# A batch's period cut from 88 to 72 schedule slots, with the normalisations on ScalarE and the exps-by-values products in whole 512-column blocks

### Which function is being tuned?

```python
h = _layernorm(x) * (1 + ca) + sa
# linear attention, 16 heads of 8, causal, no softmax, rotary q and k
q, k, v = rope(silu(h @ Wq)), rope(silu(h @ Wk)), h @ Wv
out = tril(q @ k.T) @ v                      # per head
out = _layernorm(out * sigmoid(h @ Wg1 @ Wg2)) * ln_w + ln_b
x = x + ga * (out @ Wo)
h = _layernorm(x) * (1 + cb) + sb
# softmax attention, 16 heads of 8, 512 x 512 scores each, not causal
n = _layernorm(h) * ln1_w + ln1_b
h = h + (softmax(q @ k.T / sqrt(8)) @ v) @ w_proj    # q, k, v from n @ w_qkv
# top-1 of 8 experts, 128 -> 512 -> 128 with gelu
h = h + expert_mlp(_layernorm(h) * ln2_w + ln2_b)
x = x + gb * h
```

### Which lines change?

The constants place every stage anew: the period is 72 slots, the exps lag the maxima by 25 slots and the values by 10, and each engine's list takes the exps of two batches in one pass (`both`). The normalising multiply of all five layer norms moves from VectorE to ScalarE, as scale and bias, with the bias made by one more small GpSimd operation. The second half of the rotary step moves from VectorE to GpSimd, one bf16 part of the query and key split from GpSimd to ScalarE, and the copies of h and x1 from ScalarE to DMA through two more buffers. The maximum is subtracted in two bf16 parts in place of three. The product of exps and values takes 512 columns of a head in one matmul in place of two of 256. The stages of the linear attention now all lie in `inputs` of their batch.

```diff
-DVE_STEPS = 80
-
-
-
-LAG_S2 = 16 + 8
-LAG_PV = 12
+DVE_STEPS = 71
+
+
+
+LAG_S2 = 25
+LAG_PV = 10
 EXP_RING = 4
-SHIFT = 18
-Y_AT = LAG_S2 + LAG_PV + 17
-
-
-HEAD = 12
-FIRST_HEAD = 28
-
-P_AT, PROJ_AT, LN2_AT, T2_AT, LOGITS_AT, ROUTE_AT, COUNT_AT = 14, 16, 18, 25, 27, 28, 32
-VALUES_AT = 19
-CARRY_AT = 33
-LN_SLOTS = 4
-
-CHUNK_AT, UNIT_AT, ATTEND_AT = (85, 93, 14, 22), (0, 3), (94, 15, 23, 31)
-LN_ATTN_AT, T_ATTN_AT, OUT_AT, X1_AT, LN_X1_AT, LN_H_AT, T_H_AT = 34, 40, 42, 43, 45, 53, 59
-
-KEY_AT = (61, 62)
-
-LN_X_AT, T_X_AT, QKV_AT, GATE_AT, ROPE_AT, T_QK_AT = 58, 65, (67, 68, 69, 70), 72, 74, 80
+SHIFT = 19
+Y_AT = (57, 69, 98)
+
+
+PERIOD = 72
+HEAD = 64 + LAG_S2 + LAG_PV - PERIOD
+FIRST_HEAD = 32
+
+P_AT, PROJ_AT, LN2_AT, T2_AT, LOGITS_AT, ROUTE_AT, COUNT_AT = 30, 33, 21, 39, 41, 42, 46
+VALUES_AT = 29
+
+LN_X1_AT, LN_H_AT, T_H_AT, KEY_AT = 29, 37, 44, (47, 48)
+
+LN_X_AT, T_X_AT, QKV_AT, GATE_AT, ROPE_AT, TURN_AT, T_QK_AT = 45, 51, (52, 54, 55, 56), 25, 45, 84, 66
+UNITS_AT, ATTENDS_AT = (71, 73, 75, 77, 79, 81, 82, 85), (78, 82, 83, 87)
+LN_ATTN_AT, T_ATTN_AT, OUT_AT, X1_AT = 89, 96, 98, 108
+NORM_X_AT, NORM_ATTN_AT, NORM_X1_AT, NORM_H_AT, NORM2_AT = 48, 93, 33, 42, 37
+PIECES = 1
+MASK, GATING, TAKING = 1, 1, 1
...
+        def both(i, following, s):
+
+            return [(row, at) for row, at in ((i, s), (following, s - PERIOD)) if row is not None]
...
+            def load_group(g):
+
+                heads = packed.rearrange("a p b n -> a (p b) n")
+                sp.dma_start(k_packed[:, g], heads[0, 2 * g * P:2 * (g + 1) * P, :]
+                             .rearrange("(a p) n -> p a n", p=P)).then_inc(packed_landed[g], 16)
...
+            def send_shift(i, g):
+
+                sp.wait_ge(shiftT_ready, i * HG + g + 1)
+                for j in range(HJ):
+                    r = KR * (j % 2) + SLICES - 2
+                    sp.dma_start(q_pairs[r:r + SLICES * (SHIFT_PARTS - 1) + 1:SLICES, g, j, :],
+                                 shiftT[SHIFT_PARTS * j:SHIFT_PARTS * (j + 1), g % 2, :]).then_inc(shift_landed[g % 2], 16)
+
+            def put_aside():
+
+                sp.dma_start(h_aside[:, :, :], h[:, :, :]).then_inc(set_aside, 16)
+                sp.dma_start(x1_aside[:, :, :], x1[:, :, :]).then_inc(set_aside, 16)
...
+                if has_inputs:
+                    next_x(i + 2)
+                send_shift(i, 1)
                 if has_next:
-                    pack(i + 1, i)
+                    sp.wait_ge(h_ready, i + 2)
+                if has_inputs:
+                    load_mod_cols(i + 2)
+                if has_next:
+                    sp.wait_ge(max_mm, i * NQ + 49)
+                if has_inputs:
+                    load_mod(i + 2)
+                if has_next:
+                    store_parts(i + 1)
+                if has_before:
+                    sp.wait_ge(kept, i)
+                sp.dma_start(h_kept[:, :, :], h_aside[:, :, :]).then_inc(kept_landed, 16)
+                sp.dma_start(x1_kept[:, :, :], x1_aside[:, :, :]).then_inc(kept_landed, 16)
+                if has_next:
+                    sp.wait_ge(parts_stored, (i + 1) * 16 * STORES + 16 * STORES)
+                    load_group(0)
+                send_shift(i, 2)
+                if has_next:
+                    sp.wait_ge(kept_landed, 32 * i + 32)
+                    put_aside()
+                    sp.wait_ge(s2_mm, i * NQ + 32)
+                    load_group(1)
+                if has_before:
+                    sp.wait_ge(scattered, 16 * NT * i)
+                    load_gb(i)
+                send_shift(i, 3)
+                if has_next:
+                    sp.wait_ge(s2_mm, i * NQ + 48)
+                    load_group(2)
+                    sp.wait_ge(s2_mm, i * NQ + 64)
+                    load_group(3)
+                    send_shift(i + 1, 0)
...
+            def rsqrt(ready, done, count, k=0):
 
                 pool.wait_ge(ready, count)
-                nc.gpsimd.tensor_tensor(rstd[:, :], vareps[:, :], minus_half[:, :], ALU.pow).then_inc(done, 1)
+                nc.gpsimd.tensor_tensor(rstd[:, k], vareps[:, k], minus_half[:, :], ALU.pow).then_inc(root_ready, 1)
+                roots[1] += 1
+                pool.wait_ge(root_ready, roots[0] + roots[1])
+                nc.gpsimd.tensor_tensor(offset[:, k], moments[:, k, 0, :], rstd[:, k], ALU.mult).then_inc(done, 1)
+
+            def rotate(row):
+
+                pool.wait_ge(turned, row + 1)
+                pool.wait_ge(crossed, 2 * row + 2)
+                nc.gpsimd.tensor_tensor(rot[:, :, :], rot[:, :, :], tanh_qk[:, :, :], ALU.add).then_inc(rot_ready, 1)
...
-                    pool.wait_ge(rest_ready, row * 2 + part + 1)
+                    pool.wait_ge(second_ready, row * 2 + part + 1)
                     if part == 0 and not is_row(row, 0):
                         pool.wait_ge(parts_stored, row * 16 * STORES)
-                    nc.gpsimd.tensor_tensor(parts[:, part, 1, :], rest[:, part, :],
-                                            const("ones")[:, 0:1].broadcast_to([P, S]), ALU.mult)                        .then_inc(parts_ready, 1)
-                    pool.wait_ge(parts_ready, row * 4 + 2 * part + 1)
...
+            def normalize(src, k, ready, count, signal, dst=norm):
+
+                act.wait_ge(ready, count)
+                for t in range(NT):
+                    last = nc.scalar.activation(dst[:, t, 0:P], src[:, t, :], ACT.Identity, scale=rstd[:, k, t:t + 1],
+                                                bias=offset[:, k, t:t + 1])
+                last.then_inc(signal, 1)
...
+                for part in range(2):
+                    yield KEY_AT[part] + 3
+                    act.wait_ge(rest_ready, row * 2 + part + 1)
+                    nc.scalar.activation(parts[:, part, 1, :], rest[:, part, :], ACT.Identity)\
+                        .then_inc(second_ready, 1)
...
-            def carry(row, has_before):
-
-                yield CARRY_AT
-                if has_before:
-                    act.wait_ge(kept, row)
-                nc.scalar.activation(h_kept[:, :, :], h[:, :, :], ACT.Identity).then_inc(carried, 1)
-                yield CARRY_AT + 2
-                nc.scalar.activation(x1_kept[:, :, :], x1[:, :, :], ACT.Identity).then_inc(carried, 1)
...
-                w, half = n // HJ, n % HJ // (HJ // 2)
+                w, part = n // HJ, n % HJ // (HJ // PIECES)
                 g, t = divmod(w, NT)
-                on = slice(half * S // 2, (half + 1) * S // 2)
+                on = slice(part * S // PIECES, (part + 1) * S // PIECES)
                 pe.wait_ge(exp_ready, i * EXPS + (w + 1) * HJ * EXPS // NQ)
                 if g >= 1 and t == 0:
                     pe.wait_ge(yT_ready, i * HG + g)
                 if n == 0:
                     pe.wait_ge(vones_ready, i + 1)
                     if has_before:
-                        pe.wait_ge(counts_taken, i)
+                        pe.wait_ge(x2_ready, i)
                 for j in range(HJ):
                     last = mm(bank[QR * j:QR * (j + 1), 4, on], vones[:, t, HJ * g + j, :],
-                              exps[:, w % EXP_RING, j, on], start=t == half == 0, stop=t == NT - 1,
+                              exps[:, w % EXP_RING, j, on], start=t == part == 0, stop=t == NT - 1,
                               skip_group_check=True)
-                if half:
+                if part == PIECES - 1:
...
-            def normalize(at, src, rstd_signal, count, signal, dst=norm):
-                dve.wait_ge(rstd_signal, count)
-                for t in range(NT):
-                    if t == 2:
-                        yield at + 1
-                    last = V.tensor_scalar(dst[:, t, 0:P], src[:, t, :], moments[:, 0, t:t + 1], rstd[:, t:t + 1],
-                                           ALU.subtract, ALU.mult)
-                last.then_inc(signal, 1)
...
                 exact = negmax[:, g].rearrange("p j t -> p t j")
                 step(V.tensor_copy(shift[:, g, :, :, 0], exact))
                 settle()
-                step(V.tensor_tensor(shift_rest[:, :, :], exact, shift[:, g, :, :, 0], ALU.subtract))
-                settle()
-                step(V.tensor_copy(shift[:, g, :, :, 1], shift_rest[:, :, :]))
-                settle()
-                V.tensor_tensor(shift[:, g, :, :, 2], shift_rest[:, :, :], shift[:, g, :, :, 1], ALU.subtract)\
+                V.tensor_tensor(shift[:, g, :, :, 1], exact, shift[:, g, :, :, 0], ALU.subtract)\
                     .then_inc(shift_ready, 1)
...
-            def softmax_row(i, following, has_before, has_next, has_ahead, *stages):
+            def softmax_row(i, following, has_before, has_ahead, *stages):
                 stages = [Stage(steps) for steps in stages]
                 for s in range(HEAD, SLOTS):
                     row, a = max_tile(i, following, s)
                     if row is not None:
-                        max_scores(row, a, has_ahead)
```

(168 more changed lines are left out.)

234 lines of the change are left out of this document (100 added, 134 removed).

### Where does the old version spend its time?

One profiled execution on the slowest core, in us unless ns is written; L12 is line 12 of the kernel. 1 busy time (PEld: TensorE's weight loads), 2 busy tenths in 40 slices (PEclk: granted clock), 3 DMA queues, 4 the chain that ended last, 5 costly groups with the idle time before them and its releaser, 6 DMA issues.

```text
span 1013.9 us, 18985 instructions
## 1 busy us (share of the span) xinstructions
PE 814.0 (80%) x6050; PEld 378.2 (37%) x6051; DVE 686.4 (68%) x1812; ACT 452.0 (45%) x866; POOL 285.6 (28%) x285
## 2 busy tenths in 40 slices
PE   4625688897889788978998899889988878935996
PEld 1312242343234323332334233423342232225996
DVE  3444887289848984898579857985798388342443
ACT  2002026814581458145814572457235727704663
POOL 2322202412341134113421332133213111022564
PEclk9767899999999999999999999999999999967998
DMA  4104000310131013101310231023101311065441
GB/s 127 59 18 138 8 2 20 114 34 3 62 112 35 1 60 114 31 1 60 104 41 1 60 100 45 1 60 94 52 1 43 96 52 43 2 213 140 128 127 58
DMA packets 60557, 62.38 MB, mean 62 GB/s; under 512 B 8243, under 2 KB 56136, under 8 KB 60512
## 3 DMA queue, kind: packets, MB, share of 16 engines
q1 hardware_dynamic: 56608, 52.60, 17.6%
q0 software_dynamic: 3328, 8.41, 2.3%
q10 hardware_dynamic: 576, 0.79, 0.3%
HBM read 35.96 MB, written 23.84 MB: 59 GB/s over the span
## 4 chain that ended last, share of the span: by engine, by line
PE 32%; DVE 30%; issue 23%; POOL 8%; ACT 5%; DMA 1%; DVEq 1%; POOLq 0%; SPq 0%; ACTq 0%
DVE negmax L1495 13%; PE bank L902 5%; PE bank L1124 5%; PE bank L1108 4%; PE bank L1081 4%; POOL out L715 4%; PE bank L925 3%; DVE norm L1280 3%; DVE scores_m L1302 3%; DVE stats L1259 3%; PE bank L884 2%; ACT exps L821 2%; PE bank L954 1%; PE bank L930 1%; PE bank L1024 1%
## 5 line engine op out<-in xcount | busy, mean ns | idle before, releaser
L821 ACT ACTIVATE exps<-bank 128x512 f32<-128x512 f32 x512 | 295.8, 597 | 222.9 <-PE bank L1108 219.9
L1495 DVE TENSOR_REDUCE negmax<-bank 128x1 f32<-128x512 f32 x512 | 335.7, 683 | 32.0 <-PE bank L1081 30.9
L1081 PE MATMUL bank<-k_packed,q_pairs 128*128 128x512 bf16 x512 | 198.5, 396 | 76.3 <-DVE negmax L1495 68.2
L1108 PE MATMUL bank<-q_pairs,k_packed 128*128 128x512 bf16 x512 | 188.9, 383 | 5.5 <-ACT exps L821 3.8
L599 POOL TENSOR_TENSOR rstd<-vareps,minus_half 128x4 f32<-128x4 f32 x40 | 40.7, 1019 | 488.1 <-DVE vareps L1273 488.1
L1124 PE MATMUL bank<-exps,vones 128*32 128x256 f32 x2048 | 162.5, 390 | 15.0 <-ACT yT L826 15.0
L1081 PEld LDWEIGHTS bank<-k_packed,q_pairs 128*128 128x128 bf16 x512 | 48.0, 97 | 240.4 <-DVE negmax L1495 196.8
L1302 DVE TENSOR_TENSOR scores_m<-bank,table 128x1024 f32<-128x1024 f32 x64 | 78.1, 1222 | 20.4 <-PE bank L902 19.8
L1124 PEld LDWEIGHTS bank<-exps,vones 128*32 128x32 f32 x2048 | 41.5, 108 | 112.2 <-issue 59.0
L1108 PEld LDWEIGHTS bank<-q_pairs,k_packed 128*128 128x128 bf16 x512 | 50.5, 100 | 77.0 <-ACT exps L821 40.4
L902 PE MATMUL bank<-q_blocks,kT 64*128 64x512 f32 x256 | 74.6, 667 | 4.1 <-POOL q_blocks L607 2.0
(11 more groups left out here) (168 smaller groups left out, 1038.9 us busy)
## 6 DMA issues: line engine op xcount, KB each, us to landing
k_packed<-packed_rows SPq DMA_DIRECT2D x32, 256.0 KB, 2.8
q_pairs<-packed_rows SPq DMA_DIRECT2D x128, 64.0 KB, 2.4
q_blocks<-slots SPq DMA_DIRECT2D x40, 192.5 KB, 2.5
packed_rows<-parts SPq DMA_DIRECT2D x24, 256.0 KB, 2.9
packed_rows<-parts SPq DMA_DIRECT2D x8, 384.0 KB, 2.6
packed_rows<-parts SPq DMA_DIRECT2D x24, 128.0 KB, 2.8
x<-in_x SPq DMA_DIRECT2D x8, 256.0 KB, 8.2
rows<-modulation SPq DMA_DIRECT2D x8, 256.0 KB, 8.1
```

What stands on the lines that cost most here:

```text
L821: nc.scalar.activation(exps[:, w % EXP_RING, j, :], bank[:, 2 + m % 2, :], ACT.Exp, scale=SCALE)\
L1081: mm(bank[:, a % 2, :], tile(q_pairs[:, g, j], t), k_part(g, j), start=True, stop=True)\
L1108: mm(bank[:, 2 + m % 2, :], tile(k_part(g, j), t), q_pairs[:, g, j], start=True, stop=True).then_inc(s2_mm, 1)
L1495: V.tensor_reduce(negmax[:, g, j, t:t + 1], bank[:, a % 2, :], AX, ALU.max, negate=True)\
```

### How fast was the old version?

| | |
|---|---|
| median of 3 runs | 1017.95 us (1015.95 to 1021.41) |
| profiled execution | 1016.16 us, span 1013.9 us, granted TensorE clock 0.945 |
| PE busy (matmul) | 814.0 us, 80% of the span |
| DVE busy | 686.4 us, 68% |
| ACT busy | 452.0 us, 45% |
| POOL busy | 285.6 us, 28% |
| chain that ended last, by engine | PE 32%, DVE 30%, issue 23%, POOL 8%, ACT 5% |

### Faster or slower?

The kernel now needs 4.8% less time.

The changed kernel takes 969.38 us (median of 4 runs, 969.1 to 970.1) against 1018.6 us before; the ratio is 0.9518, 95% interval 0.9491 to 0.9544. It is faster by 49 us, within the range given, and 17 us slower than the predicted 952.

The account below looks back on a forecast made before the run. The prediction took the loop as the bound, with TensorE nearest to full: a period falling from 102.4 to 92 us, over about 6.5 periods, gives 68 us; with a few us for the longer first pass, 952 us, range 912 to 995.

Parts of the forecast that it names:

- 6.5 steady periods: In the batch loop, about 6.5 periods lie in steady state, each 10.4 us shorter, which gives 68 us.
- the longer first pass: The first pass, which now holds a whole linear attention, may cost a few us.
- TensorE 95% busy: In the loop, 64 of 72 slots hold a maximum and an exp, so TensorE should seldom lack work.
- a period of 92 us: TensorE's 87 us of work per period, divided by 0.95, gives 92 us, 10.4 us less than before.
- the 87 that was summed: TensorE's busy time per period: 89.1 us, less an estimated 2 us by the whole blocks.
- VectorE at about 70 us: Per period, from 78.3 us: 20 normalising operations of 0.339 us and one rotation of 1.226 us leave, 8.0 in all.
- the whole blocks: In the product of exps and values, blocks of 512 columns save TensorE an estimated 2 us a period.
- near 57 us: ScalarE per period: 51.2 us plus 20 normalising operations of about 0.30 us, 6 us; far from a limit.
- The way to the other side: One batch's chain can't be passed in fewer slots; slots grow to 1.45 us, about 1030 us; slower by over 0.5%: 0.07.

### Why was the prediction right, and where it missed?

**Main cause.** The kernel became 49 us faster because its period, the time from one batch to the next, fell from 102.4 to 94.9 us, and two parts of the change carry that; undoing either alone gives back over half of the gain. The first is the denser schedule. Before, a 25.6 us stretch held one exp tile with VectorE 91% busy, and a 12.8 us stretch held no maximum with VectorE 36% busy; after, in a whole period read in stretches of 11.8 us, none has fewer than 6 maxima or 6 exp tiles. With 78 slots in place of 72 and nothing else changed, VectorE's and ScalarE's busy time stayed and the kernel took 998.2 us in place of 969.4. That the evener load is what the slots bring is read from these stretches; that run may also pay for stages that meet at other places. The second is the norms on ScalarE, which relieve VectorE where it is full: with the five normalising multiplies back on VectorE the kernel took 997.2 us, and TensorE's wait for the maxima rose from 25.4 to 51.6 us in four periods. With 78 slots and the norms on VectorE it took 1028.2 us, so the two gains add up and neither is the other in disguise. It was then slower than the kernel before, so the rest of the change doesn't make the gain.

**Right: the gain is the period, and some 6.5 of them.** The prediction counted 6.5 steady periods and a few us for the longer first pass. The seven intervals between the copies of the transposed keys, one per batch, shrank from 679.1 to 630.0 us in sum, the first pass grew by 2 us, the part behind the loop by 0.4.

**Missed: TensorE 95% busy, and so a period of 92 us.** With the missing records added TensorE is busy about 86.4 us a period, close to the 87 that was summed, but that is 91% of 94.9 us. The missing 2.9 us times 6.5 periods are 19 us, which is the miss of 17. The step that failed took one engine as full for the whole period. In fact TensorE is full in one part (98% between 391 and 403 us) and VectorE in another (94% between 411 and 449 us), where TensorE falls to 81%, or 84% if the three matmuls that are fewer than its weight loads lack a record. With the maxima over half the columns, which leaves out half of that work, the period fell to 90.4 us and the time to 935.4: VectorE's maxima held more than the gap to 92.

**Left out: TensorE's clock.** TensorE's matmuls are the same in four of these kernels, but their records in four periods take 342.2 us at 78 slots with the norms on VectorE (granted clock 0.95 of full speed), 336.0 at 78 slots (0.97), 330.4 after the change (0.98) and 322.9 with half the maxima (1.00). So the kernels in which TensorE waits more also show a lower clock and longer matmul records, and part of a saving on VectorE shows as shorter records of TensorE: 1.9 us a period beside the 4.5 that half the maxima took off the period. In the kernel after, between 429.8 and 436.1 us, VectorE is busy 99% and TensorE 62%, after 78% in the 6.3 us before, and the granted clock is 0.74, between its two levels of 2.4 and 1.2 GHz. How much of the longer records the clock alone makes, no run separates. These two stretches (columns: start and end, length, busy time of TensorE, its weight loads, VectorE, ScalarE and GpSimd with their counts, granted clock, DMA share, GB/s):

```profile
423.49:429.81 6.32, 4.95 (x32) 2.66 (x34) 6.11 (x22) 5.81 (x13) 2.09 (x3) 1.00 0.03 8
429.81:436.12 6.31, 3.93 (x16) 1.08 (x10) 6.24 (x20) 3.39 (x9) 3.19 (x5) 0.74 0.02 1
```

**Missed: VectorE at about 70 us.** The operations taken away were sized about right: the norms were busy 6.2 us a period, foretold 6.8, and the rotation 1.2; the split of the maxima, left out of that sum, has two operations fewer per group, another 2.1 us. But VectorE went from 79.4 only to 75.0 us. About 3.5 us came back in four tiny operations of the statistics: their groups took 27.0 us in four periods against 12.8, since some of them now run beside a wide GpSimd operation and last until it ends. With GpSimd's two row operations moved out of that place the kernel took 962.5 us, 6.9 less. Another 2 us a period are a matter of counting: records of neighbouring operations overlap, and the engine's busy time counts an overlap once. The groups of VectorE add up to 352.2 us in four periods before and 326.6 after, 25.6 less, where the engine's busy time fell by 17.6.

**Missed, without a price: the whole blocks.** The product of exps and values in blocks of 512 columns was taken to save TensorE 2 us a period, an estimate without a row behind it. By the records it was 3, but with blocks of 256 again the kernel took 964.6 us at an unchanged period of 95.1 us. The record time of these products isn't time that the period waits for; in the last batches the whole blocks even cost 5 us.

**ScalarE.** Foretold near 57 us, measured 56.4, by errors that cancel: a norm took up to 482 ns and not 300, which makes 8.1 us a period for all of them (32.2 us in four periods) in place of 6, but the sum started from 51.2 us, and the four periods before show 49.8. The copies of h and x1 that left (1.2 us) and the bf16 part that came (1.3 us), both left out of the sum, cancel too.

**The way to the other side** was that the chain of one batch can't be passed in fewer slots, so that a slot grows to 1.45 us. Slots did grow, by 13%, to 1.32 us; 22% would have eaten the gain.

**Open:** why the remaining parts of the change, at 78 slots with the norms on VectorE, are 10 us slower than the kernel before. VectorE and ScalarE are busy about as long as before there (315.3 and 198.5 us in four periods against 317.8 and 199.2), but TensorE waits 57.6 us for the maxima in place of 32.9; which placement makes these waits, no run shows. What the subtraction in two bf16 parts, the copies by DMA and the rotation on GpSimd (2.36 us there against 1.23 on VectorE) are worth, each alone, wasn't measured either.

### What carries over to other kernels?

When several in-order engines share one schedule, look at the busy time of each by stretch, not over the loop: different engines can be full at different times, and the gain of a denser schedule is the idle time that it fills. A bound taken from the fullest engine of the whole period is too low where another engine is full for two fifths of it, as VectorE was here for 38 of 95 us. Work moved off an engine pays where that engine is full, and its busy time has to be read again afterwards, as wide operations on another engine may give part of it back: here about 3.5 us a period.

### What was not expected of the hardware?

Small operations of VectorE were held by wide ones of GpSimd. The timeline of the kernel after, start, length, engine and operation:

```profile
430.23 0.15 DVE L1328 TENSOR_TENSOR moments<-stats 128x4 f32<-128x4 f32 x1
430.29 1.26 POOL L687 TENSOR_TENSOR h<-h,mod_bc 128x512 f32<-128x512 f32 x1
430.41 1.17 DVE L1330 TENSOR_SCALAR moments<-moments 128x4 f32<-128x4 f32 x1
431.49 0.15 DVE L1331 TENSOR_TENSOR moments<-moments 128x4 f32<-128x4 f32 x1
```

An operation on 4 columns that takes 0.17 us elsewhere started 0.12 us behind GpSimd's and lasted until it ended (431.55 and 431.58 us). The one just ahead of GpSimd's was not stretched. The profile counts this wait as busy time of VectorE. The maxima, which read PSUM, kept their 683 ns before and after.

The Trainium skill, page "SBUF — State Buffer", section "SBUF: two separate sides", describes this as an exclusive lock on a port pair of VectorE and GpSimd, which VectorE needs for a two-port mode, or for two SBUF inputs against a GpSimd operation that reads SBUF; whichever starts first has it for the whole instruction, and the other "fully blocks". The trace agrees: 1.17 us, ending with the GpSimd operation.

A norm of 128x128 from SBUF on ScalarE took 482 ns, where a plain copy of that size from PSUM took 302 ns before. The Trainium skill, page "ScalarE: Activation LUTs", section "What ACT_TABLE_LOAD costs", gives 186 ns + 0.833 ns per element and about 93 ns for each per-partition operand; with scale and bias so given that makes an estimate of 479 ns, and the trace agrees with its 482.
